# Two passes over the tokens: queries first; keys and values second, with the choice of tokens, its list and the weights' quantisation among their products

## The chip, the cores and the metric
The kernel runs on one core of a Trainium2 chip. The metric is the time of one execution on the device, in microseconds. Engines of the core: TensorE (PE in the profile), VectorE (DVE), ScalarE (ACT), GpSimd (POOL) and SyncE (SP, which here only issues transfers).

## What is computed
A transformer block with adaptive layer norm on x (4 x 2048 x 512, f32). Only 409 of the 2048 queries of each head attend, those of the largest norm; the outputs of the others are zero. The feed-forward works on weights and activations that are quantised to FP4 in blocks of 16.

```python
mod = (_silu(c) @ wmod)                       # six vectors of 512 for each of 4 batches
h = _layernorm(x) * (1 + ca) + sa
Q, K, V = h @ Wq.T + bq, h @ Wk.T + bk, h @ Wv.T + bv     # 16 heads of 32
_, top_idx = jax.lax.top_k(jnp.linalg.norm(Q, axis=2), 409)
attn = softmax(Q[top_idx] @ K.T / 32 ** 0.5)
out = zeros.at[top_idx].set(attn @ V) @ Wo.T + bo
x = x + ga * out
h = _layernorm(x) * (1 + cb) + sb
x = x + gb * fp4_linear(silu(fp4_linear(h, w_gate)) * fp4_linear(h, w_up), w_down)
```

## The kernel before
Every matrix product is made of three f16 products (high x high, high x low, low x high), accumulated in PSUM; so each operand is split into a high and a low f16 part. Tokens go in 16 blocks of 512. The program is a row of stages. Each stage is a block in which every engine has its own instruction list, and between stages all engines meet.

- `prepare`: six pieces of modulation (`mods`), the split of the four projection weights.
- `project`: for every token block, in this order on TensorE: queries (four groups of 12 products), keys (four), values (four), with turns (transposes by the identity) of the next block's x, of the norms and of one unit of feed-forward weights among them. VectorE makes the moments of x (`moments`), centres it (`center`), takes queries and values from PSUM, makes the norms (`sq`, `nrm`), and quantises one unit (a piece of 128 rows) of feed-forward weights per block in steps 0 to 7 (L434 to L451) and L461. ScalarE modulates (`h`, `h_hi`), GpSimd makes -1/2 powers for the deviation (L521, L523), `h_lo` and `k_lo`. SyncE loads x two blocks ahead; `store` (L341 on) issues the store of q and directly behind it the zeros of the attention output, then a unit's load, k, norms, v.
- `choose`: 31 steps of bisection over the bits of the 409th largest norm, on 64 rows (batch and head) of 2048, on VectorE; its SyncE list loads the quantised weights (`gu`, `dn`) meanwhile.
- `list_tokens`: from the marks to a list of token numbers for each head. VectorE marks (`row_at`, `low_at`), TensorE sums the marks (`ps_g`), four quarters of heads; the list goes through HBM and comes back (`lists`).
- `attend`: 64 heads, then `feed_forward`.

Of the kernel before, what the change touches and what calls it, by code (L numbers as in the profile page):

```python
# [24 lines left out]
FC = FF // P  # L25
TILES = L // P
# [46 lines left out]
class Memory:  # L73


    def __init__(self, nc, stack):
        self.nc, self.stack = nc, stack
# [7 lines left out]
    def sem(self, name):  # L85
        return self.stack.enter_context(self.nc.semaphore(name))

    def sems(self, name, n):
        return [self.sem(f"{name}{k}") for k in range(n)]

# [4 lines left out]
def prepare(nc, keep, io, scratch, con, proj):  # L95
    with ExitStack() as stack:
        m = Memory(nc, stack)
        cT = m.sb("cT", [P, KC, B], F32)
        cS = m.sb("cS", [P, KC, B], F32)
        wmod = m.sb("wmod", [P, KC, 6 * D], F32)  # L100
        mods = m.sb("mods", [B, 6, D], F32)
        sgn = m.sb("sgn", [B, D], F32)
        mag = m.sb("mag", [B, D], F32)
        raw = m.sb("raw", [B, D], F32)
        wt = m.sb("wt", [P, 4, KC, D], F32)
        psm = [m.ps(f"p0_mod{k}", [P, D]) for k in range(2)]
        pst = m.ps("p0_modT", [P, D])

        c_loaded, wmod_loaded = keep.sem("c_loaded"), keep.sems("wmod_loaded", 3)
        proj_loaded = keep.sems("proj_loaded", 4)  # L110
        consts_ready, c_silu = keep.sem("consts_ready"), keep.sem("c_silu")
        mod_ready, mod_done, mod_step = keep.sem("mod_ready"), keep.sem("mod_done"), keep.sem("mod_step")
        modT_ready, mod_stored = keep.sem("modT_ready"), keep.sem("mod_stored")
        proj_hi, proj_lo, modT_done = keep.sem("proj_hi"), keep.sem("proj_lo"), keep.sem("modT_done")
        ident_done = keep.sem("ident_done")

        with nc.Block() as block:
            @block.sync
            def _(sp):
                sp.dma_start(cT[:, :, :], io["cT"].rearrange("(k p) b -> p k b", p=P)).then_inc(c_loaded, 16)  # L120
                for k in range(3):
                    sp.dma_start(wmod[:, :, 2 * k * D:2 * (k + 1) * D],
                                 io["wmod"].rearrange("(k p) n -> p k n", p=P)[:, :, 2 * k * D:2 * (k + 1) * D])\
                      .then_inc(wmod_loaded[k], 16)
                for k, name in enumerate(("wqT", "wkT", "wvT", "woT")):
                    sp.dma_start(wt[:, k, :, :], io[name].rearrange("(k p) n -> p k n", p=P)).then_inc(proj_loaded[k], 16)

                sp.wait_ge(mod_done, 6)
                sp.dma_start(scratch["mod"], mods[:, :, :]).then_inc(mod_stored, 16)
                sp.wait_ge(mod_stored, 16)  # L130
# [8 lines left out]
            @block.scalar  # L139
            def _(act):  # L140
                act.wait_ge(c_loaded, 16)
                act.activation(cS[:, :, :], cT[:, :, :], ACT.Silu).then_inc(c_silu, 1)
                for k in range(4):
                    act.wait_ge(proj_loaded[k], 16)
                    act.activation(proj[k][0][:, :, :], wt[:, k, :, :], ACT.Copy, scale=W_UP).then_inc(proj_hi, 1)

            @block.vector
            def _(ve):
                ve.wait_ge(consts_ready, 1)
# [3 lines left out]
                for k in range(6):  # L153
                    ve.wait_ge(mod_ready, k + 1)
                    s = psm[k % 2][0:B, :]
                    if k % 3 == 0:
                        ve.tensor_copy(mods[:, k, :], s).then_inc(mod_done, 1)
                    elif k % 3 == 1:
                        ve.tensor_scalar(mods[:, k, :], s, 1.0, None, ALU.add).then_inc(mod_done, 1)
                    else:  # L160
                        n = 4 * (k // 3)
                        ve.tensor_scalar(sgn[:, :], s, 0.0, 0.5, ALU.is_ge, ALU.subtract).then_inc(mod_step, 1)
                        ve.tensor_copy(raw[:, :], s).then_inc(mod_step, 1)
                        ve.wait_ge(mod_step, n + 2)
                        ve.scalar_tensor_tensor(out=mag[:, :], in0=raw[:, :], scalar=-1.0, in1=raw[:, :], op0=ALU.mult,
                                                op1=ALU.max).then_inc(mod_step, 1)
                        ve.wait_ge(mod_step, n + 3)
                        ve.tensor_scalar(mag[:, :], mag[:, :], 0.25, 2.0, ALU.max, ALU.mult).then_inc(mod_step, 1)
                        ve.wait_ge(mod_step, n + 4)
                        ve.tensor_tensor(mods[:, k, :], sgn[:, :], mag[:, :], ALU.mult).then_inc(mod_done, 1)  # L170
# [3 lines left out]
                for k in range(4):  # L174
                    ve.wait_ge(proj_hi, k + 1)
                    ve.scalar_tensor_tensor(out=proj[k][1][:, :, :], in0=wt[:, k, :, :], scalar=W_UP,
                                            in1=proj[k][0][:, :, :], op0=ALU.mult, op1=ALU.subtract).then_inc(proj_lo, 1)

            @block.tensor
            def _(pe):  # L180
                pe.wait_ge(c_silu, 1)
                for k in range(6):
                    if k % 2 == 0:
                        pe.wait_ge(wmod_loaded[k // 2], 16)
                    need(pe, mod_done, k - 1)
                    for c in range(KC):
                        last = pe.matmul(psm[k % 2][0:B, :], cS[:, c, :], wmod[:, c, k * D:(k + 1) * D],
                                         start=c == 0, stop=c == KC - 1)
                    last.then_inc(mod_ready, 1)

                pe.wait_ge(consts_ready, 1)
                pe.wait_ge(mod_done, 6)
# [1674 lines left out]
```

## Time and profile before
| | us |
|---|---|
| timed runs, median of 3 | 3565.45 (3561.45 to 3566.11) |
| profiled execution, own time | 3534.74 |
| its span | 3532.8 |
| busy in the span: PE / DVE / ACT / POOL | 3195.4 / 2696.1 / 1032.0 / 1512.4 |

The span runs from the first to the last instruction of the profiled execution; the 1.9 us around it are the start and the end of the program. The timed runs are other executions. Shares over the whole span are means over stages with different limits, so the stages have to be read apart.

### The profile page before, as it was taken

The numbers are of one execution on the slowest core, as the hardware profiler recorded it, in microseconds if no ns is written. First come the engines' busy times: TensorE is split into PE (matmuls) and PEld (weight loads), VectorE is DVE, ScalarE is ACT, GpSimd is POOL, SyncE is SP. The second block draws the span as 40 slices with busy tenths as digits, with TensorE's granted clock in tenths as the row PEclk, the third lists the DMA queues.
The fourth block names the chain that finished last, engine by engine and source line by source line (L and its number), as shares of the span: only waits on it lengthen the run. The fifth ranks groups of instructions, "written<-read, shape, count | busy, mean of one in ns | idle before, by whom it ended". The sixth has DMA issues, their size and how long they took to land. (4 is left out here: it accounts for less than half of the span.)

```text
span 3532.8 us, 51268 instructions
## 1 busy us (share of the span) xinstructions
PE 3195.4 (90%) x16656; PEld 1485.3 (42%) x16656; DVE 2696.1 (76%) x3990; ACT 1032.0 (29%) x1454; POOL 1512.4 (43%) x1311
## 2 busy tenths in 40 slices
PE   5999999025999999999959999999999999999998
PEld 1555544011333333333324555555555555555554
DVE  4677775894666666666628899898998999989985
ACT  1333323001666666666621111111111111111111
POOL 0323332003555555555424444444444444444442
PEclk8999999556999999999979999999999999999999
DMA  5566564301322222232220101000001000010100
GB/s 191 170 202 179 189 200 146 115 0 47 84 79 79 79 79 79 79 82 81 73 82 24 31 30 33 30 27 33 30 30 33 27 33 30 30 33 27 33 21 15
DMA packets 194397, 252.71 MB, mean 72 GB/s; under 512 B 58580, under 2 KB 114260, under 8 KB 193492
## 3 DMA queue, kind: packets, MB, share of 16 engines
q1 hardware_dynamic: 177944, 245.07, 22.6%
q0 software_dynamic: 16384, 6.76, 1.0%
q8 instruction: 38, 0.62, 0.1%
q14 instruction: 31, 0.25, 0.0%
HBM read 154.68 MB, written 97.04 MB: 71 GB/s over the span
## 5 line engine op out<-in xcount | busy, mean ns | idle before, releaser
L1049 DVE TENSOR_REDUCE top<-ps_max 128x1 f32<-128x1024 f32 x384 | 463.3, 1222 | 232.3 <-PE ps_max L1194 229.4
L1137 ACT ACTIVATE p<-ps_exp,p_bias 128x820 f32<-128x820 f32 x512 | 482.9, 943 | 368.0 <-PE ps_exp L1232 362.4
L1243 PE MATMUL ps_out<-p,v_tok 128*33 128x410 f32 x2048 | 403.6, 515 | 0.0
L1013 POOL DMA_INDIRECT o_d<-o_rows,chosen x256 | 248.9, 972 | 342.9 <-DVE o_rows L1084 273.5
L1674 ACT ACTIVATE silu<-f_g 128x512 f32<-128x512 f32 (+1 forms) x192 | 107.8, 562 | 799.5 <-PE f_u L1743 799.5
L1232 PE MATMUL ps_exp<-q_exp,k_exp 98*128 98x410 f16 x1024 | 268.2, 344 | 43.6 <-ACT p L1137 43.6
L1743 PE MATMUL f_g<-gu,xT_lo 128*128 128x512 f16 (+1 forms) x768 | 278.7, 363 | 0.0
L1741 PE MATMUL f_g<-gu,xT_hi 128*128 128x512 f16 (+1 forms) x768 | 278.6, 363 | 0.0
L1742 PE MATMUL f_g<-gu,xT_hi 128*128 128x512 f16 (+1 forms) x768 | 278.5, 363 | 0.0
L994 POOL DMA_INDIRECT q_sel<-q_d,chosen x256 | 243.9, 953 | 79.6 <-issue 62.6
L1741 PE MATMUL f_u<-gu,xT_hi 128*128 128x512 f16 (+1 forms) x768 | 277.9, 362 | 0.0
L1742 PE MATMUL f_u<-gu,xT_hi 128*128 128x512 f16 (+1 forms) x768 | 277.9, 362 | 0.0
L1743 PE MATMUL f_u<-gu,xT_lo 128*128 128x512 f16 (+1 forms) x768 | 277.9, 362 | 0.0
L1763 PE MATMUL f_d<-dn,hT_hi 128*128 128x512 f16 x704 | 268.5, 381 | 0.0
L1764 PE MATMUL f_d<-dn,hT_hi 128*128 128x512 f16 x704 | 268.2, 381 | 0.0
L1765 PE MATMUL f_d<-dn,hT_lo 128*128 128x512 f16 x704 | 268.1, 381 | 0.0
L1194 PE MATMUL ps_max<-k_max,q_max 96*128 96x512 f16 x768 | 214.6, 389 | 1.3 <-DVE top L1049 1.1
L1628 POOL TENSOR_TENSOR res<-x,f_z 128x512 f32<-128x512 f32 x64 | 81.1, 1268 | 287.3 <-DVE f_z L1538 287.3
L1605 POOL TENSOR_SCALAR f_rstd<-f_mv 128x1 f32<-128x1 f32 x64 | 88.1, 1377 | 226.0 <-DVE f_mv L1497 226.0
L1232 PEld LDWEIGHTS ps_exp<-q_exp,k_exp 98*128 98x128 f16 x1024 | 59.0, 97 | 286.8 <-ACT p L1137 219.0
L1243 PEld LDWEIGHTS ps_out<-p,v_tok 128*33 128x33 f32 x2048 | 97.8, 110 | 189.9 <-issue 182.3
L1622 POOL TENSOR_TENSOR q_xq<-q_xn,q_scale 128x1408 f32<-128x1408 f32 x64 | 165.7, 2589 | 16.2 <-DVE q_xn L1415 8.9
(211 smaller groups left out, 6452.2 us busy)
## 6 DMA issues: line engine op xcount, KB each, us to landing
k_max<-k_d SPq DMA_DIRECT2D x192, 128.0 KB, 2.9
k_exp<-k_d SPq DMA_DIRECT2D x192, 128.0 KB, 2.5
v_d<-v SPq DMA_DIRECT2D x16, 1056.0 KB, 7.4
v_tok<-v_d SPq DMA_DIRECT2D x64, 264.0 KB
x<-in_x SPq DMA_DIRECT2D x16, 1024.0 KB, 6.2
q_d<-q SPq DMA_DIRECT2D x16, 1024.0 KB, 6.0
o_d<-zeros SPq DMA_DIRECT2D x16, 1024.0 KB, 8.1
a_in<-o_d SPq DMA_DIRECT2D x64, 256.0 KB, 2.6
```

Of the source, the lines that this page charges most:

```text
L994: pool.indirect_dma_start(q_sel[u][0:n, t, :], None, q_rows, bass.IndirectOffsetOnAxis(ap=con["chosen"][0:n, t, h:h + 1], axis=0))\
L1013: pool.indirect_dma_start(o_rows, bass.IndirectOffsetOnAxis(ap=con["chosen"][0:n, t, h:h + 1], axis=0), o_rows_of[u][0:n, t, :], None).the ...
L1049: ve.tensor_reduce(top[:, t, half:half + 1], ps[:, :, :].rearrange("p a n -> p (a n)"), AX.X, ALU.max, negate=True).then_inc(max_done, 1)
L1137: act.activation(p32[k % PB][:, :, :], ps_exp[:, :, 0:NQ], ACT.Exp, bias=con["p_bias"][:, 0:1], scale=scale).then_inc(p_done, 1)
L1232: last = pe.matmul(ps_exp[:, s, 0:NQ], k_exp[u][:, at:at + P], q_exp[u][:, :], start=True, stop=True)
L1243: last = pe.matmul(ps_out[at:at + VCOLS, 0:NQ], v_tok[u][:, t, :], p32[k % PB][:, s, :], start=k == 0, stop=k == STEPS - 1)
L1741: pe.matmul(o, xT_hi[:, c, :], w_hi[:, c, c0:c0 + n], start=c == 0, stop=False)
L1742: pe.matmul(o, xT_hi[:, c, :], w_lo[:, c, c0:c0 + n], start=False, stop=False)
L1743: last = pe.matmul(o, xT_lo[:, c, :], w_hi[:, c, c0:c0 + n], start=False, stop=c == KC - 1)
L1763: pe.matmul(ps_d[:, :], hT_hi[:, c, :], w_hi[:, c, :], start=c == 0, stop=False)
L1764: pe.matmul(ps_d[:, :], hT_hi[:, c, :], w_lo[:, c, :], start=False, stop=False)
L1765: last = pe.matmul(ps_d[:, :], hT_lo[:, c, :], w_hi[:, c, :], start=False, stop=c == FC - 1)
```

## The change
The four stages before the attention become two.

- `queries`: one pass over the 16 blocks that makes h and q only. h (both parts) is written to a scratch in HBM, `h_d`, except that of the last two blocks, which stays in SBUF. Two pieces of modulation are made here. x has three buffers. Squares move to ScalarE. The weights of keys, values and output are loaded and split in turns 2 to 11.
- `keys_values`: a second pass over the blocks (the last two first), which loads h again and makes keys and values: eight groups of products per block, 128 in all. Hung on the number of a group (`at`) are: the search, one bit per group from group 8, now on 128 rows of 1024 (two rows a head, whose counts TensorE adds, `add_halves`); four pieces of modulation; the ranks (group 40 on); the marks in eight halves (49 to 56) and their sums (53 to 60); the list (67). Units of weights are quantised in half blocks 0, 1 and 15 to 27, with the last step on GpSimd.
- `attend`: SyncE's slot 3 first loads the feed-forward weights.

```diff
-def prepare(nc, keep, io, scratch, con, proj):
+def queries(nc, keep, io, scratch, con, proj, h_hi, h_lo):
+    PROJ_IN = {2: 1, 6: 2, 9: 3}
+    PROJ_AT = {5: 1, 8: 2, 11: 3}
...
+            def _(sp):
+                def load(n):
+                    need(sp, h_turned, (n - 2) * KC)
+                    sp.dma_start(xt[n % 3][:, :, :], x_blocks[n]).then_inc(x_loaded[n % 3], 16)
...
+                for n in range(BLOCKS):
+                    if n + 2 < BLOCKS:
+                        load(n + 2)
+                    if n in PROJ_IN:
+                        load_weights(PROJ_IN[n])
+                    if n < BLOCKS - 2:
+                        spill(n)
+                    if n >= 2:
+                        store_norms(n - 2)
+                    sp.wait_ge(q_done, n * TB + TB)
+                    sp.dma_start(q_blocks[n], q32[n % 2][:, :, :]).then_inc(q_stored[n % 2], 16)
...
+                inverse_deviation(0)
+                inverse_deviation(1)
+                low_of_h(0)
+                for n in range(BLOCKS):
+                    if n + 2 < BLOCKS:
+                        inverse_deviation(n + 2)
+                    if n + 1 < BLOCKS:
+                        low_of_h(n + 1)
...
+                for n in range(BLOCKS):
+                    if n + 2 < BLOCKS:
+                        moments(n + 2)
+                    take_queries(n, 0)
+                    if n + 2 < BLOCKS:
+                        center(n + 2)
+                    take_queries(n, 1)
+                    if n >= 1:
+                        norms(n - 1)
+                    take_queries(n, 2)
+                    if n in PROJ_AT:
+                        low_of_weights(PROJ_AT[n])
+                    take_queries(n, 3)
...
+def keys_values(nc, keep, io, scratch, con, proj, h_hi, h_lo):
+    ORDER = [BLOCKS - 2, BLOCKS - 1] + list(range(BLOCKS - 2))
+    GROUPS = 2 * KC
+    CHOOSE = GROUPS
+    MODS_AT = {GROUPS + 1: 2, GROUPS + 3: 3, 2 * GROUPS + 1: 4, 2 * GROUPS + 3: 5}
+    RANK = 5 * GROUPS
+    MARK = 6 * GROUPS + 1
+    SUM = MARK + 4
+    LIST = 8 * GROUPS + 3
+    UNIT_IN = {2 * 7 + 1 + k - 2 if k >= 2 else k: k for k in range(UNITS)}
...
+                def units(s, g):
+                    if unit_at(s, g) is not None and unit_at(s, g) + 1 < UNITS:
+                        load_unit(unit_at(s, g) + 1)
+                    if last_unit(s, g) is not None:
+                        store_unit(last_unit(s, g))
...
+                for s in range(BLOCKS):
+                    sp.dma_start(o_blocks[s], zeros[:, :].unsqueeze(1).to_broadcast([P, TB, D])).then_inc(con["o_zeroed"], 16)
+                    units(s, 0)
+                    store_keys(s)
...
+                    if s * GROUPS < SUM + PARTS <= (s + 1) * GROUPS:
+                        sp.wait_ge(taken, PARTS)
+                        for h in range(QH):
+                            sp.dma_start(list_blocks[h], blocks_of[h:HIGH * QH:QH, :, h, :]).then_inc(list_moved, 16)
+                        sp.wait_ge(list_moved, 16 * QH)
+                        sp.dma_start(lists[:, :], scratch["list"]).then_inc(list_in, 16)
+                    units(s, KC)
+                    if s + 2 < BLOCKS:
+                        load_h(s + 2)
+                    store_values(s)
...
+                        if 0 <= k < BITS:
+                            count_trial(k)
+                        if unit_at(s, g) is not None:
+                            for step in (2 * (g % KC), 2 * (g % KC) + 1):
+                                quantise(unit_at(s, g), step)
+                        if g % KC and last_unit(s, g) is not None:
+                            low_of_unit(last_unit(s, g), g % KC - 1)
...
+                        if 0 <= at - MARK < PARTS:
+                            mark(at - MARK)
...
+                        if g > KC:
+                            take_values(s, g - KC - 1)
+                        if 0 <= k < BITS:
+                            keep_trial(k)
...
+                def slot(i, u):
+                    if isinstance(i, int) and i == 3:
+                        load_weights()
```

SyncE's list before, in the token loop (x is the load two blocks ahead, q_d the store of the queries, o_d the zeros):

```order
29 L331 DMA x<-in_x 128x4x512 [waits h_turned]
30 L344 DMA q_d<-q_1 128x4x512 [waits q_done]
31 L345 DMA o_d<-zeros 128x4x512
32 L338 DMA f_src<-in_w_gate 128x512 [waits f_read]
33 L339 DMA f_src<-in_w_up 128x512
34 L350 DMA k_d<-k_hi 128x4x512 [waits klo_done]
35 L350 DMA k_d<-k_lo 128x4x512
```

And after, in the pass of the queries (h_d is the scratch of h):

```order
20 L192 DMA q_d<-q_0 128x4x512 [waits q_done]
21 L155 DMA x<-in_x 128x4x512 [waits h_turned]
22 L165 DMA h_d<-h_hi 128x2048 [waits hlo_done]
23 L165 DMA h_d<-h_lo 128x2048
24 L170 DMA nrm_d<-nrmT 16x512 [waits nrmT_done]
25 L192 DMA q_d<-q_1 128x4x512 [waits q_done]
```

The load of x stands directly behind the store of the queries now; before, it stood ahead of that store, with the keys' and values' stores between it and the store of the block before.

VectorE's list after, one turn of the same pass (q_mm are the products in PSUM):

```order
47 L237 BN_STATS stats<-x 128x6 [waits x_loaded2]
48 L237 BN_STATS stats<-x 128x6 x3
49 L241 BN_AGGR mv<-stats 128x2 [waits stats_done]
50 L241 BN_AGGR mv<-stats 128x2 x3
51 L261 SCALAR_TENSOR_TENSOR q_1<-q_mm,bq 128x512 [waits q_ready,q_stored1,sq_done]
52 L247 TENSOR_SCALAR x<-x,mv,rstd 128x512 [waits rstd_done]
53 L247 TENSOR_SCALAR x<-x,mv,rstd 128x512 x3
54 L261 SCALAR_TENSOR_TENSOR q_1<-q_mm,bq 128x512 [waits q_ready]
55 L267 TENSOR_REDUCE nrm<-sq 128x64 [waits nrm_turned,sq_done]
56 L261 SCALAR_TENSOR_TENSOR q_1<-q_mm,bq 128x512 [waits q_ready] x2
```

A turn now begins with the moments, which wait for x; before, they stood behind the takings of the four queries.

VectorE's list after, in the second pass, the quantisation of a unit in the second half of a block (f_src is the unit, f_ps its turned bank, v the values):

```order
442 L661 TENSOR_REDUCE f_amax<-f_src 128x64 [waits f_loaded]
443 L664 TENSOR_SCALAR f_scale<-f_amax 128x64 [waits f_done,f_step]
444 L666 RECIPROCAL f_inv<-f_scale 128x64 [waits f_step]
445 L668 SCALAR_TENSOR_TENSOR f_src<-f_src,f_inv 128x1024 [waits f_step]
446 L684 SCALAR_TENSOR_TENSOR f_lo<-f_ps,f_hi 128x512 [waits fhi_done]
447 L692 SCALAR_TENSOR_TENSOR v<-mm,bv 128x16x32 [waits v_ready,v_stored]
448 L671 TENSOR_SCALAR f_magic<-f_src 128x1024 [waits f_step]
449 L673 TENSOR_SCALAR f_magic<-f_magic 128x1024 [waits f_step]
450 L684 SCALAR_TENSOR_TENSOR f_lo<-f_ps,f_hi 128x512 [waits fhi_done]
451 L692 SCALAR_TENSOR_TENSOR v<-mm,bv 128x16x32 [waits v_ready]
452 L675 TENSOR_TENSOR f_src<-f_src,f_magic 128x1024 [waits f_step]
453 L678 TENSOR_TENSOR f_quant<-f_src,f_magic 128x1024 [waits f_turned,f_step]
```

These steps were spread over a whole block (queries, keys and values); they now stand within four groups of the second pass, and the multiplication by the scale, which followed them on VectorE, is on GpSimd.

## Rows read from the trace of the kernel before

**Rows 1.** Busy time by stage: us, (instructions), TensorE's granted clock, DMA share, GB/s

```profile
66.25:615.00 548.75, 547.77 (x2740) 273.69 (x2740) 379.65 (x509) 172.51 (x220) 168.63 (x76) 1.00 0.57 177
...
623.40:749.40 126.00, 0.00 (x0) 0.00 (x0) 112.63 (x199) 0.00 (x0) 0.00 (x0) 0.50 0.19 73
749.40:826.40 77.00, 35.35 (x148) 20.30 (x148) 49.92 (x295) 4.09 (x4) 1.06 (x6) 0.72 0.01 2
```

**Rows 2.** Timeline of TensorE in a steady block: start, us, operation

```profile
607.26 0.38 PE L632 MATMUL mm<-wv_hi,h_lo 128*128 128x512 f16 x1
...
607.47 0.60 PE L616 MATMUL f_ps<-ident,f_quant 128*128 128x128 f32 x4
...
607.91 0.38 PE L630 MATMUL mm<-wv_hi,h_hi 128*128 128x512 f16 x1
```

**Rows 3.** Timeline of VectorE and SyncE in steady blocks

```profile
284.58 0.69 DVE L478 SCALAR_TENSOR_TENSOR q<-mm,bq 128x512 f32<-128x512 f32 x1 [0.57 <-PE mm L632]
...
285.43 0.39 SPq L344 DMA_DIRECT2D q_d<-q  x1
...
490.77 2.46 DVE L405 BATCH_NORM_STATS2 stats<-x 128x6 f32<-128x512 f32 x4
493.39 0.38 DVE L409 BATCH_NORM_AGGREGATE mv<-stats 128x2 f32<-128x6 f32 x4 [0.16 <-DVE stats L405]
...
501.29 2.28 DVE L493 TENSOR_REDUCE nrm<-sq 128x64 f32<-128x2048 f32 x1
```

**Rows 4.** DMA issues of the page: count, KB each, us to landing

```profile
q_d<-q SPq DMA_DIRECT2D x16, 1024.0 KB, 6.0
o_d<-zeros SPq DMA_DIRECT2D x16, 1024.0 KB, 8.1
...
f_src<-in_w_gate SPq DMA_DIRECT2D x11, 256.0 KB, 2.7
...
gu_d<-f_hi SPq DMA_DIRECT2D x22, 128.0 KB, 5.3
```

**Rows 5.** Timeline of the first token block

```profile
54.56 1.05 POOL L523 TENSOR_TENSOR rstd<-rstd,minus_half 128x4 f32<-128x4 f32 x1
55.65 1.92 DVE L416 TENSOR_SCALAR x<-x,mv,rstd 128x512 f32<-128x512 f32 x4 [1.67 <-POOL rstd L523]
...
66.25 0.61 PE L630 MATMUL mm<-wq_hi,h_hi 128*128 128x512 f16 x1 [4.72 <-POOL h_lo L530]
```

**Rows 6.** Timeline of GpSimd and VectorE side by side, in two places

```profile
469.36 2.14 POOL L530 TENSOR_TENSOR h_lo<-h,h_hi 128x1024 f16<-128x1024 f32 x1 [7.36 <-ACT h_hi L561]
...
469.81 3.17 DVE L461 TENSOR_TENSOR f_quant<-f_quant,f_scale 128x1408 f32<-128x1408 f32 x1
...
2605.90 2.59 POOL L1622 TENSOR_TENSOR q_xq<-q_xn,q_scale 128x1408 f32<-128x1408 f32 x1
...
2606.70 1.83 DVE L1396 TENSOR_SCALAR q_scale<-q_amax 128x32 f32<-128x32 f32 x1
```

**Rows 7.** Timeline of the search, the count of one bit

```profile
631.87 2.34 DVE L715 TENSOR_SCALAR_CACHE_REDUCE t_a<-t_nrm,t_trial 64x2048 f32<-64x2048 f32 x1
```

**Rows 8.** Timeline of the list: marks, sums, and the turn of the list

```profile
756.52 2.44 DVE L817 SCALAR_TENSOR_TENSOR l_row_at<-l_high,l_row 128x256 f16<-128x256 f16 x7
758.87 8.75 DVE L820 TENSOR_SCALAR l_low_at<-l_low 128x256 f16<-128x256 f16 x64
...
778.69 7.12 PE L836 MATMUL l_ps<-l_low_at,l_row_at 128*112 128x512 f16 x32 [2.16 <-DVE l_low_at L820]
...
825.07 0.53 PE L842 MATMUL l_turn<-ident,l_lists 64*128 64x64 f16 x4 [17.24 <-DMA l_lists<-list_d]
```

**Rows 9.** Groups by line and shape, 150 to 550 us: count, busy us, mean ns

```profile
L544 POOL TENSOR_TENSOR k_lo<-k,k_hi 128x2048 f16<-128x2048 f32 x12 | 48.9, 4075 | 0.0
...
L440 DVE SCALAR_TENSOR_TENSOR f_src<-f_src,f_inv 128x1024 f32<-128x1024 f32 x8 | 9.8, 1225 | 0.3
```

**Rows 10.** Busy time while the feed-forward weights load

```profile
630.00:635.00 5.00, 0.00 (x0) 0.00 (x0) 4.50 (x12) 0.00 (x0) 0.00 (x0) 0.50 1.01 426
```

More of the change, by code:

```diff
@@ L124, in _ @@
                       .then_inc(wmod_loaded[k], 16)
[L125 to L130, printed above, removed]
+                load(0)
+                load_weights(0)
+                load(1)
@@ L137, in _ @@
                                    base=0, pattern=[[-1, P]], channel_multiplier=1).then_inc(consts_ready, 1)
[L139 to L145, printed above, removed]
+                pool.memset(half[:, :], -0.5).then_inc(half_set, 1)
@@ L151, in _ @@
                 ve.memset(con["p_bias"][:, :], P_LOG_UP)
[L153 to L170, printed above, removed]
+                ve.wait_ge(mod_ready, 1)
+                ve.tensor_copy(mods[:, 0, :], mm[0][0:B, :]).then_inc(mod_done, 1)
+                ve.wait_ge(mod_ready, 2)
+                ve.tensor_scalar(mods[:, 1, :], mm[1][0:B, :], 1.0, None, ALU.add).then_inc(mod_done, 1)
+                moments(0)
                 ve.wait_ge(modT_ready, 1)
@@ L173, in _ @@
                   .then_inc(modT_done, 1)
[L174 to L177, printed above, removed]
+                center(0)
+                low_of_weights(0)
+                moments(1)
+                center(1)
+                ve.wait_ge(bq_loaded, 16)
@@ L814, in _ @@
-                for q in range(QUARTERS):
-                    need(ve, summed, q - 1)
-                    for c in range(HIGH):
-                        ve.scalar_tensor_tensor(out=row_at[q % 2][:, :, c, :], in0=high[:, q, :, :], scalar=float(c),
-                                                in1=row[:, :, :], op0=ALU.is_equal, op1=ALU.mult)
-                    for c in range(LOW):
-                        made = ve.tensor_scalar(low_at[q % 2][:, c, :, :], low[:, q, :, :], float(c), None, ALU.is_equal)
-                    made.then_inc(marked, 1)
@@ new lines, in mark @@
+                def mark(p):
+                    q, s = divmod(p, 2)
+                    need(ve, summed, p - 1)
+                    if s == 0:
+                        for c in range(HIGH):
+                            ve.scalar_tensor_tensor(out=row_at[q % 2][:, :, c, :], in0=high[:, q, :, :], scalar=float(c),
+                                                    in1=row[:, :, :], op0=ALU.is_equal, op1=ALU.mult)
+                    for c in range(HALF):
+                        made = ve.tensor_scalar(low_at[p % 2][:, c, :, :], low[:, q, :, :], float(s * HALF + c), None, ALU.is_equal)
+                    made.then_inc(marked, 1)
@@ new lines, in _ @@
+                ve.memset(v32[:, :, :, HD:VCOLS], 1.0).then_inc(ones_set, 1)
+                ve.memset(zeros[:, :], 0.0).then_inc(zeros_set, 1)
+                ve.memset(best[:, :], 0).then_inc(settled, 1)
+                ve.memset(ones[:, :], 1.0).then_inc(pairs_set, 1)
+                for k in range(2):
+                    ve.tensor_tensor(pair[:, k * BH:(k + 1) * BH], con["ident"][:, 0:BH], con["ident"][:, BH:P], ALU.add)\
+                      .then_inc(pairs_set, 1)
+                ve.memset(shift[:, 0:BH], 0.0).then_inc(pairs_set, 1)
@@ L829, in _, with three @@
             @block.tensor
             def _(pe):
-                for q in range(QUARTERS):
-                    pe.wait_ge(marked, q + 1)
-                    need(pe, taken, q - 1)
+                def three(out, s_hi, s_lo, m_hi, m_lo):
+                    for k in range(KC):
+                        pe.matmul(out, s_hi(k), m_hi(k), start=k == 0, stop=False)
+                        pe.matmul(out, s_hi(k), m_lo(k), start=False, stop=False)
+                        last = pe.matmul(out, s_lo(k), m_hi(k), start=False, stop=k == KC - 1)
+                    return last
@@ new lines, in modulation, with add_halves @@
+                def modulation(k):
+                    n = k - 2
+                    pe.wait_ge(wmod_in[n // 2], 16)
+                    need(pe, mod2_done, n - 1)
+                    for c in range(KC):
+                        at = (c * 2 + n % 2) * D
+                        last = pe.matmul(g_ps[n % 2][0:B, :], con["c_silu"][:, c, :], work[n // 2][:, at:at + D],
+                                         start=c == 0, stop=c == KC - 1)
+                    last.then_inc(mod2_ready, 1)
+                def add_halves(k):
+                    pe.wait_ge(counted, k + 1)
+                    pe.matmul(c_ps[:, 0:1], pair[:, :], count[:, :], start=True, stop=True).then_inc(summed_up, 1)
```

1156 lines of the change are left out of this document (606 added, 550 removed).

## The prediction, as made before the result

> **What bounds the kernel now.** I read the stages first: busy time of every engine in the stretches before the attention [rows 1]. From 66.25 to 615 us TensorE is busy 547.8 of 548.75 us with its clock at 1.00, the 2.4 GHz level: 16 token blocks, 34.3 us each, bound by products. From 623.4 to 749.4 it has nothing: the search runs on VectorE alone (112.6 of 126.0 us). From 749.4 to 826.4 the list is made, TensorE 35 of 77 us. Attention starts at 826.4, and from there the change touches only one set of loads. So the forecast is the new start of attention against 826.4. The change can hide at most 203 us (126 + 77) and a part of the first 66. Next I read how long one step of each engine takes, and what it waits for, since two passes on one core can be bound by other engines than one pass.
>
> **Products.** A 128x512 product starts 0.215 us after the one before it (607.26 to 607.47), and four turns by the identity add 0.44 us (607.47 to 607.91) [rows 2]. A query block has 48 products and 20 turns: 10.3 + 2.2 = 12.5 us. A key and value block has 96: 20.7 us, or eight groups of 2.59.
>
> **First pass: the load of x is late.** Of its loads only three are issued ahead. SyncE's turn n issues the load of x(n+2), but SyncE gets there only when all four queries of n-1 are taken; VectorE's turn n begins at that same moment, with the moments of x(n+2). So each turn waits a whole load. I write T for the moment at which the fourth query is taken (in the row, 284.58 + 0.69), and follow VectorE to the next T:
> - Load: the store of q is issued first (0.16 us later, 0.39 us long [rows 3]); x directly behind it, as the zeros are now. Those land 8.1 us after their issue, q alone 6.0 [rows 4]. With 0.6 ahead: T + 8.7.
> - Moments: 490.77 to 493.77 is 3.0 us [rows 3]. T + 11.7.
> - GpSimd's power: VectorE waits 1.67 us for it where nothing else holds GpSimd [rows 5]. T + 13.4.
> - Centring, 1.9 us when free [rows 5]. But here GpSimd's next instructions in line, not waiting for anything any more, are the two subtractions h_lo of block n+1, 2.14 us each. Now they never meet a centring. Where a GpSimd operation on SBUF runs, VectorE's operation on SBUF stands: f_quant takes 3.17 us behind an h_lo, and a 32-element TENSOR_SCALAR 1.83 us, ending with a GpSimd operation that began 0.8 us before it [rows 6]. The centring is a TENSOR_SCALAR too, so I add both subtractions, 4.2 (bounds: 0, if VectorE gets in first and keeps its turn, and 4.3). T + 19.5.
> - Two queries, the sums of norms (2.28 [rows 3]) and two queries more at 0.6 each, one of them already under the power's wait: T + 23.5.
>
> TensorE's 12.5 us lie inside 23.5; its gap of some 9 us may drop its clock (first products after a pause are 0.61 us long, against 0.38 [rows 5, 2]), which costs about 2.5 us and is also covered. Thirteen turns have such a load (x3 to x15): 13 x 23.5 = 306. Three low parts of weights on VectorE (as long as a 2,048-element sum) add 7.
>
> Start: two pieces of modulation instead of six, and x is loaded beside the weights. With loads that land 2.5 us per MB apart (the zeros against q), two slow pieces of modulation, moments, power and centring, I get x0 centred at 24 us; GpSimd then wants the moments of x1 before it makes h_lo of block 0, and that in turn holds up the centring of x1. First product at about 38.6 instead of 66.25, first T at 53. The last two blocks and the tail (product-bound, then squares, norms, a store): 32.5. End of the pass: 53 + 306 + 7 + 32 = 398.
>
> **Second pass.** From 398:
> - Block 0: 4.9 us until full speed, 20.7 and two units' turns: 26.5.
> - Search (groups 8 to 39): 32 x 2.59 = 83; the addition of halves on TensorE, 0.2 each: 6; four pieces of modulation at 3.4 plus 2.5 of waiting: 16; first stores of a unit, late for its buffer (see below): 4; rest 2.5. In sum 111.5. The chain fits: counting 1,024 elements is half of 2.34 plus small steps [rows 7], 2.3 us in all, under 2.8 us of a group. So the search itself is hidden, as meant.
> - Block 5 with the ranks: 22.
> - Marks and list sums (groups 48 to 60): VectorE's marks are 2.44 + 8.75 us for a quarter [rows 8], as halves 6.8 and 4.4; the sums are 3.5 us a half on TensorE (7.12 for 32). Mark p waits for sum p-2, v of group 53+c stands behind mark 4+c on VectorE, and group 56+c on TensorE waits for that v. That is a closed chain for c = 0, 1, 2: TensorE stands 7.5, 5.2 and 7.5 us and comes back at low clock. 13 x 2.59 + 8 x 3.45 + 20 + 7.5 = 89, and 4 for a k_lo of GpSimd that holds up the marks: 93.
> - The list goes out and comes back in 17.2 us [rows 8], and SyncE stands in it. The load of unit 3 is queued behind it, VectorE's quantisation behind the load, the low part of unit 2 behind that, and TensorE's turn behind that (9 us of standing). Until unit 4 is done: 46.
> - Units 5 to 10, six half blocks. Each starts with a load that can't be issued before the unit ahead is read: 0.9 + 2.7 us [rows 4]. Landing to landing: 3.7 for the load; steps 0 and 1, 1.4; 2 and 3, 1.8 (1.23 for the product with the inverse [rows 9], its length taken for the other steps that read or write f32 once per element, about half for those that run at twice the rate); a low part, 0.7 like a query's taking [rows 3]; 4 and 5, 1.4; a low part, 0.7; 6 and 7, 2.4; some 0.25 of waits: 12.35. In a block's second half three takings of v come between, 14.2. There k_lo (4.08 us [rows 9]) also stands before the second step, 2.8: 17.0. TensorE needs 11.2. Sum 3 x (12.35 + 17.0) = 88.
> - Units 11 to 14, 1,408 wide: 15.3 and 18.9 in turn, 68.4.
> - Four half blocks of plain products: 41. Last store and barriers: 11.6.
>
> Sum: 26.5 + 111.5 + 22 + 93 + 46 + 88 + 68.4 + 41 + 11.6 = 508. Attention starts at 906, 80 us later than now.
>
> **Feed-forward weights.** They now load in the attention's slot 3. 8.65 MB at 426 GB/s [rows 10] is 20 us in SyncE's queue ahead of a k_max that TensorE wants some 18 us after it is asked for: 5 us, 6 with the clock.
>
> **Sum.** 3534.7 + 80 + 6 = 3621 against the profiled execution. The three timed runs have their median 0.87% above that one, so 3621 x 3565.45 / 3534.7 = 3652; I say **3650**, slower by 2.4%.
>
> **A page's rule.** The Trainium skill, "SBUF — State Buffer", section "Who interferes with whom", says that VectorE and GpSimd take a pair of ports as an exclusive lock, and that whoever starts first keeps it for the whole instruction. By that rule a centring that starts first pays nothing and h_lo waits instead, which is the second rival below. The trace agrees that the later one stands completely: 1.83 us for 32 elements.
>
> **The rivals.**
> - Load hidden, products bound (the other side). If x landed before VectorE asks and nothing else held it, a turn would be 12.5 us; the pass would end 143 us earlier, at 3650 - 143 = 3507. It decides at 23.5 - 92 / 13 = 16.4 us a turn: below that the kernel is faster. For it: TensorE is always busy in that stage now. Against: the order of SyncE's rows, where the load stands behind a wait for the last query. Chance 0.08. The same in the second pass alone: at its products it would take 16 x 20.7 + 28 for the sums + 14 for modulation + 15 for turns + 6 for the additions + 17 at its ends = 411 us, 97 less, 3553. Chance 0.04.
> - The centring goes first. Then 19.3 a turn, 55 us less: 3595. For it: its wait and GpSimd's end together, VectorE starts 0.04 us after GpSimd's end. Against: GpSimd's next instruction needs no signal from another engine. Chance 0.22.
> - Stores of units late. The high part of the next unit waits until four stores of this one have landed: issue 3 us and 5.3 to landing [rows 4] make 9 instead of the 6 that I hide, on 12 half blocks: 36 us more, 3686. Chance 0.14.
> - Nothing in net, the hidden stages paying just for the new waits: a turn near 16.5 us. Chance 0.05.
> - My forecast: 0.47.
>
> **Range.** 3575 to 3695: from the centring first with some luck in the second pass to the late stores. It leaves out the product-bound pass and half of the no-change case. Its own range without the other cases is 3625 to 3675. This kernel's runs can tell 0.2%, 7 us, from no change. Faster 0.12, same 0.05, slower 0.83.
>
> **What the profile would show.** Right: TensorE about half busy until 400 us; VectorE idle some 8 us in each turn before the moments, released by the load of x; centrings of 2 us or more; attention at 906. Wrong: turns of 12 to 16 us, or an attention that begins before 826.

## The result, and the profile after

The changed kernel takes 3640.1 us (median of 4 runs, 3638.1 to 3641.3); the kernel before takes 3565.8 us on the same chip. The ratio is 1.0208, 95% interval 1.0192 to 1.0224: the change makes the kernel 2.1% slower. Of all timed runs below one, of `units_two_buffers`, took 4908.7 us at a granted clock of 0.637 and is left out of its ratio. The profiled execution after has a span of 3636.2 us and a granted clock of 0.953.

I read it in the order of the prediction: stages, one turn of the first pass, the second pass, the attention. First the busy time by stage in the profile after (the columns of [rows 1]):

```profile
50.00:350.00 300.00, 189.72 (x873) 100.59 (x872) 171.03 (x221) 100.28 (x106) 72.99 (x52) 0.80 0.44 149
...
415.00:527.00 112.00, 110.42 (x513) 49.92 (x512) 77.69 (x190) 19.69 (x22) 18.23 (x5) 0.99 0.57 167
...
549.00:638.00 89.00, 68.76 (x282) 33.30 (x281) 58.49 (x301) 13.98 (x18) 10.96 (x2) 0.85 0.26 81
638.00:690.00 52.00, 38.37 (x177) 17.98 (x175) 30.04 (x37) 8.12 (x12) 9.87 (x4) 0.90 0.55 159
690.00:850.00 160.00, 133.74 (x602) 63.80 (x603) 107.20 (x123) 38.74 (x54) 42.28 (x15) 0.91 0.76 217
```

Where before had 548 of 549 us busy on TensorE at full clock, and then 203 us of search and list [rows 1], the first pass now has TensorE busy 190 of 300 us with the clock at 0.80. The search (415 to 527) is hidden as meant: 110.4 of 112 us busy. The marks (549 to 638), the list (638 to 690) and the units (690 to 850) leave gaps again. Attention's first load is issued at 888.73; before at 826.39. So 62.3 us come from ahead of the attention.

One turn of the first pass, on VectorE, GpSimd and TensorE (start, us, operation, and in brackets the idle time before it and what ended it):

```profile
235.92 0.68 DVE L261 SCALAR_TENSOR_TENSOR q<-q_mm,bq 128x512 f32<-128x512 f32 x1
244.79 2.47 DVE L237 BATCH_NORM_STATS2 stats<-x 128x6 f32<-128x512 f32 x4 [8.20 <-DMA x<-in_x]
...
249.60 5.51 DVE L247 TENSOR_SCALAR x<-x,mv,rstd 128x512 f32<-128x512 f32 x4 [1.34 <-POOL rstd L214]
...
255.63 2.27 DVE L267 TENSOR_REDUCE nrm<-sq 128x64 f32<-128x2048 f32 x1
```

```profile
248.52 1.04 POOL L214 TENSOR_TENSOR rstd<-rstd,minus_half 128x4 f32<-128x4 f32 x1
249.53 4.38 POOL L220 TENSOR_TENSOR h_lo<-h,h_hi 128x1024 f16<-128x1024 f32 x2
```

```profile
245.66 0.38 PE L376 MATMUL q_mm<-wq_hi,h_lo 128*128 128x512 f16 x1
255.16 1.97 PE L357 MATMUL tp<-ident,x 128*128 128x128 f32 x8 [9.12 <-DVE x L247]
256.92 0.63 PE L374 MATMUL q_mm<-wq_hi,h_hi 128*128 128x512 f16 x1
```

VectorE takes the fourth query and then stands 8.20 us for x. It does so once in each of 13 turns, 8.05 to 10.06 us, 115.9 us in the table of waits or 8.9 a turn. The centring takes 5.51 us where it took 1.92 [rows 5]: GpSimd's two h_lo began 0.07 us before it. TensorE waits 9.12 us for the centring and starts again at half speed (0.63 us a product, the 1.2 GHz level, against 0.38). By the page that the prediction cites (the Trainium skill, "SBUF — State Buffer", section "Who interferes with whom") the first to start keeps the ports for its whole instruction; the rows agree.

In the second pass, TensorE's waits while the marks are made (table of waits, 547 to 638 us: total, times, longest):

```profile
PE mm L882 <- DVE v L692: 20.2, 3, 7.6
```

SyncE's timeline with the list, and the load of unit 3 behind it:

```profile
638.79 13.49 SPq L614 DMA_DIRECT2D list_d<-l_blocks  x16
653.37 0.50 SPq L616 DMA_DIRECT2D l_lists<-list_d  x1
653.92 0.58 SPq L554 DMA_DIRECT2D f_src<-in_w_gate  x1
```

VectorE, which waits 11.73 us for that load, and TensorE's one wait for a k_max behind the feed-forward weights, in the attention:

```profile
657.49 1.22 DVE L661 TENSOR_REDUCE f_amax<-f_src 128x64 f32<-128x1024 f32 x1 [11.73 <-DMA f_src<-in_w_up]
```

```profile
985.66 1.89 PE L1327 MATMUL ps_max<-k_max,q_max 96*128 96x512 f16 x4 [10.00 <-DMA k_max<-k_d]
```

**A surprise in the attention.** Between the two profiles the attention's start moved by 62.3 us, but the span by 103.4. From the first load of the attention to its last k_max product the two take 941.4 and 982.9 us. 12.3 of the 41.5 are one head that takes 26.8 instead of 14.5 us, the one behind the weights' load. The other 29 are spread over heads 5 to 60, the ones in the loop: 15.1 us a head instead of 14.5. ScalarE's exponentials (8 a head) in 200 us of that loop, before and after:

```profile
L1137 ACT ACTIVATE p<-ps_exp,p_bias x110: 943/943/945, 1100.6 to 1298.9; 128x820 f32<-128x820 f32 x110
```

```profile
L1270 ACT ACTIVATE p<-ps_exp,p_bias x106: 930/943/944, 1159.8 to 1358.8; 128x820 f32<-128x820 f32 x106
```

The diff touches nothing in these heads. Laid over one another, TensorE's records of a head agree to 0.01 us up to the place below. Then ScalarE starts 0.56 us after the product in the first profile and 1.21 us after it in the second, with no instruction in between that it waits for. VectorE, which waits there for another product, is late by nearly as much (0.93 and 1.46 us of waiting):

```profile
1247.32 0.52 PE L1232 MATMUL ps_exp<-q_exp,k_exp 98*128 98x410 f16 x2
...
1247.88 0.94 ACT L1137 ACTIVATE p<-ps_exp,p_bias 128x820 f32<-128x820 f32 x1 [1.01 <-PE ps_exp L1232]
...
1248.03 0.15 DVE L1061 TENSOR_REDUCE top<-ps_misc 26x1 f32<-26x4 f32 x1 [0.93 <-PE ps_misc L1210]
```

```profile
1302.87 0.52 PE L1365 MATMUL ps_exp<-q_exp,k_exp 98*128 98x410 f16 x2
...
1304.08 0.94 ACT L1270 ACTIVATE p<-ps_exp,p_bias 128x820 f32<-128x820 f32 x1 [1.66 <-PE ps_exp L1365]
1304.12 0.15 DVE L1194 TENSOR_REDUCE top<-ps_misc 26x1 f32<-26x4 f32 x1 [1.46 <-PE ps_misc L1343]
```

The timed median of before lay 30.7 us above its profiled execution (3565.45 against 3534.74); that of after lies 2.0 above. Stages and weights together are 62.3 + 12.3 = 74.6 us; the timed medians differ by 74.4. So it looks as if the timed runs of both kernels have the slow loop, and only the first profile of before did not.

### The profile page after: what moved, and what is told of

It reads as the page before. It is cut to its first block and busy times, and to the rows that moved or that the text cites. A ratio compares the mean times of both kernels' runs of the same rounds, so it can differ in the third digit from the quotient of the medians.

```text
span 3636.2 us, 50675 instructions
## 1 busy us (share of the span) xinstructions
PE 3262.3 (90%) x16716; PEld 1511.8 (42%) x16716; DVE 2650.4 (73%) x3931; ACT 1067.1 (29%) x1474; POOL 1527.1 (42%) x1326
## 5 line engine op out<-in xcount | busy, mean ns | idle before, releaser
L1801 ACT ACTIVATE xT_hi<-f_t 128x512 f16<-128x512 f32 x64 | 38.2, 597 | 457.7 <-PE f_t L1862 457.7
```

## The experiments

Every ratio is to the kernel before, timed on the same chip in the same job; 0.01 of ratio is 35.7 us. The chips of the jobs differ by up to 0.7% in the time of before, so ratios are compared and not times.

**before_again**: the kernel before, unchanged.

> The kernel before, unchanged, for a second profile. In the profile after, the loop of heads in the attention runs 15.1 us a head where the first profile of before has 14.5; TensorE's records agree to some ns, but the semaphore that a product sets comes up to 0.7 us late. Theory (the first profile of before was the odd one: its own time is 30 us under the timed median): this profile shows 15.1 us a head too, and a time of 3562 to 3569 us. Rival (the change brought the late signals): 14.5 us a head again, and a profiled time near 3535.

3585.2 us, with a median of 3583.6 for the other runs of before on that chip (so the absolute times that I expected don't apply); 15.4 us a head in the loop, and 105 exponentials where the first profile has 110:

```profile
L1137 ACT ACTIVATE p<-ps_exp,p_bias x105: 930/943/945, 1100.5 to 1299.8; 128x820 f32<-128x820 f32 x105
```

The attention up to its last k_max product is 46 us longer than in the first profile of the same kernel. The change did not bring the slow loop: the first profile of before was the odd one.

**e1_x_early**: three loads of x are issued at the start instead of two, and each later one a turn earlier: turn n issues x of n+3.

```diff
+                load(2)
                 for n in range(BLOCKS):
-                    if n + 2 < BLOCKS:
-                        load(n + 2)
+                    if n + 3 < BLOCKS:
+                        load(n + 3)
```

> The change with the load of x one turn earlier in SyncE's list (three are issued at the start, and turn n issues x of n+3). Theory (each of 13 turns waits 8.2 us for x, and nothing else stands there): turns of 14.4 us in place of 22.6, the pass of the queries 107 us shorter, about 3533 us, faster than before (3566). Rival (another late thing takes the place of x: the store of q, or TensorE after its gap): a gain under 60 us, above 3580.

Ratio 0.9871 (0.9854 to 0.9889), 0.0337 or 120 us less than the change, and 1.3% faster than before. Turns of 13.9 us (16.1 with a low part of weights); the 13 turns take 187.1 us in place of 304.0. VectorE no longer waits for x; the centring is as long as it was:

```profile
179.18 2.46 DVE L238 BATCH_NORM_STATS2 stats<-x 128x6 f32<-128x512 f32 x4
...
183.59 5.53 DVE L248 TENSOR_SCALAR x<-x,mv,rstd 128x512 f32<-128x512 f32 x4 [0.97 <-POOL rstd L215]
```

**e2_low_first**: GpSimd's two lines in the other order.

```diff
                 for n in range(BLOCKS):
-                    if n + 2 < BLOCKS:
-                        inverse_deviation(n + 2)
                     if n + 1 < BLOCKS:
                         low_of_h(n + 1)
+                    if n + 2 < BLOCKS:
+                        inverse_deviation(n + 2)
```

> The change with GpSimd's two lines in the other order: h_lo of block n+1 ahead of the power of block n+2, so that the two subtractions run while VectorE waits for x, and none beside the centring. Theory (the centring of 5.5 us is 1.9 us of work and 3.6 of standing behind GpSimd's h_lo): centrings of 1.9 to 2.1 us, turns of 19.0 us, 13 x 3.6 = 47 us less, 3593 us. Rival (the centring is long for another reason, transfers into SBUF for one): centrings stay over 4 us and the time within 10 us of 3640.

Ratio 1.0074 (1.0057 to 1.0091), 48 us less than the change. Turns of about 19 us without a low part of weights, and the centring at its free length while h_lo falls into the wait for x:

```profile
237.10 2.47 DVE L237 BATCH_NORM_STATS2 stats<-x 128x6 f32<-128x512 f32 x4 [8.80 <-DMA x<-in_x]
...
241.53 1.91 DVE L247 TENSOR_SCALAR x<-x,mv,rstd 128x512 f32<-128x512 f32 x4 [0.97 <-POOL rstd L214]
```

**e3_both**: both edits.

> Both edits. VectorE's turn would be 3.0 + 0.7 + 1.4 + 1.9 + 0.7 + 2.3 + 1.3 = 11.3 us, under TensorE's 12.5 us, so TensorE bounds the pass: turns of 12.6 to 13.2 us, 3640 - 13 x 9.6 = 3515 us. Rival (the power now waits for h_lo, which comes from the middle of TensorE's turn, and this closes a longer chain): turns of 15 us or more, above 3540.

Ratio 0.9871 (0.9852 to 0.989), no better than x early alone. The 13 turns take 182.6 us (14.0 on average, 10.7 to 17.8), where 12.6 to 13.2 each were expected and 15 for the rival. The rival's chain is there, with a smaller price: the centring is short again, but the power stands behind the second h_lo, which comes out of the middle of TensorE's turn.

```profile
157.38 1.91 DVE L248 TENSOR_SCALAR x<-x,mv,rstd 128x512 f32<-128x512 f32 x4 [4.63 <-POOL rstd L215]
```

**e4_halves**: x early, and the two halves of h_lo around the power.

```diff
...
+                    if n + 1 < BLOCKS:
+                        low_of_h(n + 1, (0,))
                     if n + 2 < BLOCKS:
                         inverse_deviation(n + 2)
                     if n + 1 < BLOCKS:
-                        low_of_h(n + 1)
+                        low_of_h(n + 1, (1,))
```

> The load of x one turn earlier, and on GpSimd the first half of h_lo of block n+1 ahead of the power of block n+2, the second half behind it. With x early alone a turn was 13.9 us, 5.5 of it the centring beside two h_lo; with both halves ahead of the power VectorE waited 4.6 us for the power instead. Theory (the first half is there before the moments are, so only one half of h_lo, 2.1 us, can meet the centring): centrings of 1.9 to 4.1 us and turns of 12.3 to 12.8, TensorE's own; 13 x 1.3 = 17 us less than with x early alone, a ratio to before of 0.982. Rival (TensorE's turns then come no earlier and the same wait moves to GpSimd's first half): turns of 13.5 us or more, 0.986 or more.

Ratio 0.9829 (0.9814 to 0.9844), as expected. The turns were not: six take 12.0 to 12.1 us and seven 13.6 to 15.4, in some of which the power still stands in the way (VectorE waits up to 3.8 us for it). The mean is 13.3, between the 12.3 to 12.8 of the theory and the 13.5 of the rival. The centring takes 3.71 us in place of 5.51; TensorE is busy 166 of 172 us of that stretch:

```profile
176.51 3.71 DVE L250 TENSOR_SCALAR x<-x,mv,rstd 128x512 f32<-128x512 f32 x4 [3.62 <-POOL rstd L215]
```

```profile
50.00:222.00 172.00, 166.15 (x884) 89.30 (x883) 148.73 (x223) 99.74 (x108) 74.47 (x52) 0.99 0.75 253
```

**w_spread**: one weights' load in each of slots 0 to 3, two in slot 4, each behind the slot's own loads.

```diff
...
                 def slot(i, u):
-                    if isinstance(i, int) and i == 3:
-                        load_weights()
                     if has(i, 2):
...
                         load_v(i + 1, 1 - u)
+                    if isinstance(i, int) and i < 5:
+                        for k in ((0,), (1,), (2,), (3,), (4, 5))[i]:
+                            load_weights(k)
```

> The change with the feed-forward weights' six loads spread over the attention's slots 0 to 4, each behind that slot's own loads instead of all six ahead of slot 3's. Theory (in the profile after, TensorE waits 10 us for one k_max and comes back at a low clock, some 12 us, and nothing else of the weights' load is on the path): the fourth head takes 14.5 us in place of 26.8, 3640 - 12 = 3628 on the first chip, a ratio to before of 1.017. Rival (the loads cost the same wherever they stand in the attention, since they share the DMA queues with k_max, k_exp and v): heads 1 to 5 together still 10 us over 5 x 14.5, ratio 1.020 or more.

Ratio 1.0166 (1.0149 to 1.0183), 15 us less. The head that took 26.8 us takes 14.5. The loop stays at 15.1 us a head, so its slowness doesn't come from the stall either.

**marks_behind_values**: in groups with a mark, VectorE takes the value first.

```diff
-                        if 0 <= at - MARK < PARTS:
-                            mark(at - MARK)
+                        marking = 0 <= at - MARK < PARTS
+                        if marking and g > KC:
+                            take_values(s, g - KC - 1)
+                        if marking:
+                            mark(at - MARK)
...
-                        if g > KC:
+                        if g > KC and not marking:
                             take_values(s, g - KC - 1)
```

> The change with VectorE's taking of a value ahead of the mark that stands in the same group. Theory (the marks stop TensorE because the value that frees its bank is queued behind a mark, a closed chain three times, 20 us): the stretch from group 48 to group 60 falls from 90 us to 70 to 75, ratio 1.015. Rival (VectorE's own marks are the bound, 8 of 5 us and 4 of 2.4 us and the takings): 85 us or more, ratio 1.019 or more.

Ratio 1.0135 (1.0118 to 1.0152), 26 us less. From group 48 to the end of group 60 64.9 us in place of 89.8, more than the 20 us of standing, since the clock stays up (1.00 in place of 0.85):

```profile
547.00:612.00 65.00, 61.86 (x286) 31.73 (x285) 59.00 (x303) 13.39 (x17) 10.37 (x2) 1.00 0.38 115
```

**list_late**: the list's stores four at a time behind the units' loads, its return and its turn later.

```diff
-    LIST = 8 * GROUPS + 3
+    LIST = 10 * GROUPS + 3
...
+                    if s in (8, 9):
+                        list_out(2 * (s - 7) - 1)
                     units(s, KC)
...
                     store_values(s)
+                    if s in (7, 8):
+                        list_out(2 * (s - 7))
+                    if s == 9:
+                        sp.wait_ge(list_moved, 16 * QH)
+                        sp.dma_start(lists[:, :], scratch["list"]).then_inc(list_in, 16)
```

> The change with the list's sixteen stores behind the loads of units 3 and 4, four at a time, its return two blocks later, and its turn on TensorE 16 groups later. Theory (SyncE stands 16 us in the list while the load of unit 3 is queued behind it, 9 us of it on the path): from the end of the sums to the end of unit 4 38 us in place of 47, ratio 1.018. Rival (SyncE's wait is covered by the quantisation of unit 2, or four stores at a time delay the units as much): 45 us or more, ratio 1.020 or more.

Ratio 1.017 (1.0153 to 1.0187), 14 us less; groups 61 to 71 take 35.9 us in place of 46.8. Unit 3's load is issued at 643.00, not 653.92:

```profile
643.00 0.36 SPq L554 DMA_DIRECT2D f_src<-in_w_gate  x1
...
646.39 7.16 SPq L595 DMA_DIRECT2D list_d<-l_blocks  x4
```

**units_two_buffers**: f_src twice, so that a unit's load need not wait for the unit ahead.

```diff
-                    need(sp, f_read, i)
+                    need(sp, f_read, i - 1)
+                    f_src, loaded = f_srcs[i % 2], f_loaded[i % 2]
```

> The change with two buffers for a unit of feed-forward weights (f_src), so that a unit's load is issued at the start of the unit ahead instead of at its end. Theory (on units 5 to 14 a half block is VectorE's closed chain from landing to landing, 3.7 us of it the load): half blocks of units 5 to 10 go from 12.4 and 17.0 to 11.2 (TensorE's work) and 13.3 us, those of units 11 to 14 from 15.3 and 18.9 to about 12 and 15.2; from the start of unit 5 to the end of unit 14 125 us in place of 153, 28 us less, a ratio to before of 1.013. Rival (the stores of the unit ahead, or GpSimd's scaling, set the pace, not the load): under 10 us less.

Ratio 1.0182 (1.0162 to 1.0202), 9 us less. This interval meets that of the change, so the gain rests on the profile: groups 72 to 111 take 146.5 us in place of 153.3. By its size that is the rival (under 10 us), but not by its reason. The load was free to go, but its place in SyncE's list was not reached. In the profile below it is issued 5.6 us after the half block's first quantisation step (742.4), behind zeros whose issue alone takes 4.78 us, and lands 8.1 us later:

```profile
743.15 4.78 SPq L606 DMA_DIRECT2D o_d<-zeros  x1
747.97 0.80 SPq L555 DMA_DIRECT2D f_src<-in_w_gate  x1
...
756.09 1.22 DVE L662 TENSOR_REDUCE f_amax<-f_src 128x64 f32<-128x1024 f32 x1 [4.36 <-DMA f_src<-in_w_up]
```

**units_zeros_behind**: the same, with the zeros behind the unit's load and stores.

```diff
-                    sp.dma_start(o_blocks[s], zeros[:, :].unsqueeze(1).to_broadcast([P, TB, D])).then_inc(con["o_zeroed"], 16)
                     units(s, 0)
+                    sp.dma_start(o_blocks[s], zeros[:, :].unsqueeze(1).to_broadcast([P, TB, D])).then_inc(con["o_zeroed"], 16)
```

> Two buffers for a unit, and in SyncE's list the zeros of the attention output behind the load and the stores of the unit instead of ahead of them. Two buffers alone took 7 us where 28 were expected: the load was then issued 5.6 us after the half block began, behind 4.8 us of issue of the zeros, and landed 8.1 us later. Theory (the place in SyncE's list sets the landing now): VectorE's waits for f_src vanish, the stretch from group 72 to group 112 falls from 153 us (146 with two buffers) to about 130, ratio to before 1.014. Rival (what stands is ScalarE's wait for the stores of the unit ahead, and k_lo of GpSimd): 140 us or more, ratio 1.017 or more.

Ratio 1.0157 (1.0142 to 1.0173), 9 us less again, with intervals that meet once more; groups 72 to 111 take 139.4 us, 7.1 less. Both edits together give 14 of the 23 us expected, next to the rival's 140. Its reason is not the main one here: in these groups VectorE still waits 14.2 us for units (34.3 in the profile after, 21.3 with two buffers) and 1.8 for ScalarE's high parts; TensorE waits 17.1 us for low parts. In one half block of two the long issue has only changed hands. The load of the unit that now stands directly behind the loads of h and the store of v takes as long to issue as the zeros did there, and lands late:

```profile
732.03 0.45 SPq L585 DMA_DIRECT2D v_d<-v  x1
732.52 4.90 SPq L555 DMA_DIRECT2D f_src<-in_w_gate  x1
737.47 0.45 SPq L556 DMA_DIRECT2D f_src<-in_w_up  x1
...
743.33 1.22 DVE L662 TENSOR_REDUCE f_amax<-f_src 128x64 f32<-128x1024 f32 x1 [3.81 <-DMA f_src<-in_w_up]
```

**all_together** and **all_unrolled**: all edits that gained; then the same with the attention's loop written out.

```diff
-            for i in range(5):
-                slot(i, i % 2)
-            with eng.Fori(2, (BH - 4) // 2) as g:
-                slot(g * 2 + 1, 1)
-                slot(g * 2 + 2, 0)
-            for i in range(BH - 3, BH):
+            for i in range(BH):
                 slot(i, i % 2)
```

> All edits so far that made it shorter: x one turn earlier, the halves of h_lo around the power, weights spread over five slots, the list late, the marks behind the values, two buffers for a unit with the zeros behind. By the sum of the single gains (120 + 17 + 12 + 12 + 25 + 22 us): 3640 - 208 = 3432, a ratio to before of 0.963. Rival (the list and the marks fed the same wait of unit 3, so that their gains overlap by some 10 us, and the units' by as much): 0.967 to 0.970.

> All edits together, and the attention's loop over heads 5 to 60 written out, so that every wait is against a constant and no engine branches. In seven of eight profiles so far with the loop, heads 5 to 60 take 15.1 to 15.5 us and the ones ahead of the loop 14.5, while TensorE's records stay alike and some of its semaphores come 0.2 to 0.8 us late. Theory (the late semaphores belong to the loop, its registers and branches): 14.5 us a head throughout, about 45 us less than with the loop, ratio to before 0.953. Rival (they belong to the traffic of the attention in its steady state, or to the execution, whatever the code): 15.1 us or more a head from head 5 on, ratio 0.964 to 0.968.

Together: ratio 0.9658 (0.9645 to 0.9671). The single gains in ratio add up to 0.9625 (1.0208 less 0.0337, 0.0042, 0.0042, 0.0038, 0.0073 and 0.0051), 12 us apart, which lies within the noise of a sum of so many measured ratios. In the profiles the attention starts at 704.9 us, where the single shifts add up to 697.4, so about 7 us overlap ahead of it: less than the 20 of the rival. Unrolled: 0.9506 (0.9493 to 0.9519), 54 us less again and 4.9% faster than the kernel before. Every head from the second to the last takes 14.4 to 14.5 us. ScalarE's exponentials in 200 us, with the loop and without:

```profile
L1285 ACT ACTIVATE p<-ps_exp,p_bias x104: 930/943/945, 999.9 to 1198.9; 128x820 f32<-128x820 f32 x104
```

```profile
L1280 ACT ACTIVATE p<-ps_exp,p_bias x111: 944/944/946, 1000.7 to 1199.5; 128x820 f32<-128x820 f32 x111
```

(The count in the expectation is wrong: the loop was slow in 12 of the 13 profiles with it.)

## Why the prediction was right, and where it was off

The forecast was 3650 us; it came out at 3640.1, in the forecast's own range, and slower as said. Term by term, in us, from the profile after:

| Term | forecast | measured |
|---|---|---|
| first T | 53 | 49.6 |
| 13 turns with three low parts of weights | 313 | 304.0 |
| tail of the first pass | 32.5 | 31.3 |
| block 0 of the second pass, from the end of the first | 26.5 | 35.0 |
| search, groups 8 to 39 | 111.5 | 105.4 |
| block 5 with the ranks | 22 | 22.1 |
| marks and sums, to group 60 | 93 | 89.8 |
| until unit 4 is done | 46 | 46.8 |
| units 5 to 10 | 88 | 87.6 |
| units 11 to 14 | 68.4 | 65.7 |
| last blocks, stores, barriers | 52.6 | 51.5 |
| start of the attention | 906 | 888.7 |
| stall by the weights | 6 | 12.3 |

- **The load of x** was the right step: 8.9 us of waiting a turn on average against the 8.7 from T of the sum, and without it the kernel is faster than before, as the rival on the other side said. That rival's turn of 12.5 us was not reached by the load alone (13.9), because the centring stays held.
- **The centring** was held by GpSimd as said, and the rival in which it goes first did not occur. The term was a little too large: 3.6 us of standing, not 4.2. The centring is four instructions; the two that meet an h_lo (2.1 us each) take 2.34 us each and end 0.3 us behind it, so a part of their own 0.5 us lies inside. The other two take 0.53 us.
- **The closed chain of the marks**: TensorE was to stand 7.5, 5.2 and 7.5 us; it stands 20.2 us in three waits of 7.59, 5.15 and 7.50.
- **The list**: 46.8 us against 46. Moving it gives 10.9 us, where the sum held 9 of standing.
- **The units**: the sum is right and its reason is not. I built 12.35 and 17.0 us a half block from the time that one buffer costs. TensorE's half blocks came out as 12.8 and 16.9, 11.2 and 16.9, 11.9 and 17.9, but a second buffer took away 7 us of 28, and the place of the zeros 7 more. The load was late for what stands ahead of it in SyncE's list as much as for its buffer. (A slip beside it: 12.35 and three takings of 0.7 make 14.45, not 14.2.) The rival of late stores would have added 36 us to this stretch; ScalarE does wait 26.5 us there for stores to land, but the stretch is no longer than the sum.
- **The weights**: mis-sized by half. TensorE waits 10.0 us, where I had 5, and the head is 12.3 us longer.
- **Block 0** was 8.5 us too cheap: VectorE waits 9.05 us there for unit 1, which is loaded only when unit 0 is read, and TensorE then 6.7 us for its low part; the sum had no term for it. The search had 6 us too much.
- **From profile to median**: I multiplied by the 0.87% that lay between the first profile of before and its timed runs. The step gave the right size for a reason that I didn't know, and that is luck. As far as the profiles show, those 31 us are the slow loop of the attention, which both kernels have in their timed runs and only that profile lacked; no timed run of before from that job has a trace that would prove it. With the measured terms the sum is 3565.45 + 62.3 + 12.3 = 3640.1. That it meets the median to a tenth is chance, since the loop alone differs by up to 0.5 us a head between profiles. Luck is also in the stages: they came out 17 us shorter than forecast, and the weights 6 longer.

What stays open: what makes the loop slow. It is shown that it is not the change (before_again), not the weights' stall (w_spread), and that writing the loop out ends it (all_unrolled); why one profile of before ran at full speed with the loop is not.

## What to carry to other kernels

When two passes replace one, ask of every load where it stands in its queue's list relative to a wait that the new order has put there: one line moved ahead of a wait was worth 120 us here and turned the change from 2.1% slower into 1.3% faster. Work taken off the critical path does not show if the pass that should cover it is no longer bound by the same engine. And before a sum rests on one profile, compare its own time with the timed runs: a gap of 0.9% may be a stage that ran differently.

## What I had not expected of the hardware

- **Late starts in a loop.** In the attention's loop ScalarE and VectorE start up to 0.65 us late behind a product (1.21 against 0.56 us after its start). In the head laid over above this happens at two places, 0.65 and 0.23 us. 12 of 13 profiles have it: 15.1 to 15.6 us a head in place of 14.5. Whether the product ends late, its signal is late or the waiting engines are cannot be seen, since the ends of products are modelled. The size goes with the chip: 15.1 us a head in the job where before takes 3567.6 us, 15.4 to 15.6 in the two where it takes 3583.6 and 3588.7, which over 56 heads is about the difference between these chips. Written out, the same heads take 14.5 and the kernel 54 us less. The Trainium skill, "Runtime: NRT & Kernel Launch", section "Instruction fetch mechanics", says that a taken branch can force a fetch of instructions and that kernels therefore prefer unrolling. The advice fits; that the cause is a fetch is not shown here.
- **An issue that takes ten times as long.** The issue of the zeros takes SyncE 0.46 to 0.51 us in the profile of before and 0.63 to 6.84 us, median 4.31, in that of after, where in most blocks it stands directly behind two loads of h and the store of v. It goes with the place and not with the zeros: in units_zeros_behind, from 650 us on, the first load of a unit takes 3.5 to 6.3 us in that place and 1.0 to 2.5 us behind the stores of k, and the zeros behind a unit 1.1 to 2.7. In SyncE's list a transfer can thus hold up the next one by its issue alone. The summary of that line (count, shortest, median and longest issue in ns), before and after:

```profile
L345 SPq DMA_DIRECT2D o_d<-zeros x16: 457/478/508, 80.6 to 592.9; - x16
```

```profile
L605 SPq DMA_DIRECT2D o_d<-zeros x16: 628/4312/6835, 389.2 to 861.5; - x16
```
